# Order of the products of two layers in the routed stage of an audio tower: two and two in place of one and one

**Profile.** One profiled execution on the slowest core, in us unless ns is written; L12 is line 12 of the kernel. 1 busy time (PEld: TensorE's weight loads), 2 busy tenths in 40 slices (PEclk: granted clock), 3 DMA queues, 4 the chain that ended last, 5 costly groups with the idle time before them and its releaser, 6 DMA issues. The chain is left out here.

```text
span 3239.5 us, 54775 instructions
## 1 busy us (share of the span) xinstructions
PE 2877.7 (89%) x14948; PEld 2367.9 (73%) x14948; DVE 1994.2 (62%) x7433; ACT 1621.9 (50%) x3238; POOL 879.3 (27%) x770
## 2 busy tenths in 40 slices
PE   7999688999999889999998898999898974999997
PEld 5888577777777777777777777777777753777775
DVE  3321677777777777777777777777777752322332
ACT  2210455555555555555555555555555542555554
POOL 0000111111221111112211111122111132887887
PEclk9999899999999999999999999999999986999999
DMA  5321400000000000000000000000000005889997
GB/s 168 127 103 63 141 20 25 16 15 16 17 20 16 16 23 16 15 16 18 20 16 19 20 15 15 16 19 18 16 21 18 13 19 170 211 210 213 214 210 150
DMA packets 145338, 200.25 MB, mean 62 GB/s; under 512 B 45808, under 2 KB 120944, under 8 KB 145136
## 3 DMA queue, kind: packets, MB, share of 16 engines
q1 hardware_dynamic: 80960, 164.06, 16.6%
q0 software_dynamic: 62592, 34.19, 7.2%
q10 hardware_dynamic: 1584, 0.15, 0.0%
HBM read 140.27 MB, written 59.94 MB: 62 GB/s over the span
## 5 line engine op out<-in xcount | busy, mean ns | idle before, releaser
L855 ACT ACTIVATE a<-bank,ntau 111x221 f32<-111x221 f32 (+1 forms) x1024 | 400.0, 443 | 621.2 <-DVE ntau L1019 613.5
L1003 DVE MAX8 cand<-bank 111x8 f32<-111x221 f32 (+1 forms) x1024 | 352.8, 386 | 369.8 <-PE bank L756 350.4
L802 PE MATMUL bank<-at_full,v_full 111*128 111x222 f32 (+1 forms) x2048 | 515.6, 375 | 70.4 <-ACT at_full L876 69.9
L756 PE MATMUL bank<-k_full,q_only 128*111 128x222 f32 (+1 forms) x2048 | 501.1, 369 | 2.7 <-ACT a L855 2.7
L802 PEld LDWEIGHTS bank<-at_full,v_full 111*128 111x128 f32 (+1 forms) x2048 | 366.7, 195 | 177.6 <-ACT at_full L876 160.7
L1496 POOL DMA_INDIRECT out_T<-yrow,ids x264 | 407.0, 1542 | 156.1 <-issue 83.8
L756 PEld LDWEIGHTS bank<-k_full,q_only 128*111 128x111 f32 (+1 forms) x2048 | 375.7, 184 | 41.2 <-issue 11.8
L1006 DVE MATCH_REPLACE8 z_rest<-cand,bank 111x221 f32<-111x221 f32 (+1 forms) x1024 | 379.8, 379 | 0.0
L876 ACT ACTIVATE at_full<-bank 111x442 f32<-111x442 f32 x512 | 275.4, 538 | 204.5 <-PE bank L788 203.4
L1101 POOL DMA_INDIRECT bins<-xrow,slot_i x256 | 353.1, 1379 | 86.9 <-issue 74.9
L1010 DVE MAX8 cand<-z_rest 111x8 f32<-111x221 f32 (+1 forms) x1024 | 349.0, 383 | 37.6
(11 more groups left out here) (199 smaller groups left out, 5184.5 us busy)
## 6 DMA issues: line engine op xcount, KB each, us to landing
wb<-wblk SPq DMA_DIRECT2D x88, 768.0 KB
raw<-in_xT SPq DMA_DIRECT2D x32, 792.0 KB, 5.5
xr<-bins SPq DMA_DIRECT2D x88, 216.0 KB, 2.7
h_scratch<-stage SPq DMA_DIRECT2D x8, 888.0 KB, 4.9
h_next<-h_scratch SPq DMA_DIRECT2D x32, 222.0 KB, 6.7
h_res<-h_scratch SPq DMA_DIRECT2D x32, 222.0 KB, 2.5
out_T<-brow SPq DMA_DIRECT2D x32, 222.0 KB
wblk<-wpack SPq DMA_DIRECT2D x9, 512.0 KB, 2.9
```

What stands on the lines that cost most here:

```text
L756: last = nc.tensor.matmul(z[u % 2][0:NI[c], c * TP:(c + 1) * TP], q_only[j][p][:, q0:q0 + NI[c]], k_full[p][:, b * TP:(b + 1) * TP], start ...
L802: last = nc.tensor.matmul(y[:, b * TP:(b + 1) * TP], v_full[0:n, b, jc, cols], at_full[u % 2][0:n, jc, :], start=u == 0 and jc == 0, stop= ...
L855: last = nc.scalar.activation(a[u % 2][0:NI[c], c, 0:T], z[u % 2][0:NI[c], c * TP:c * TP + T], ACT.Relu, bias=ntau[0:NI[c], u, c:c + 1])
L1003: nc.vector.max(cd[0:NI[c], c, 0:8], zu[0:NI[c], c * TP:c * TP + T])
```

**Timings so far.**

| quantity | before |
|---|---|
| median of 3 runs | 3231.39 us (3230.75 to 3234.77) |
| the profiled execution's own time | 3241.22 us |
| its span | 3239.5 us |
| PE busy over the span | 2877.7 us (89%) |
| first-layer products of the routed stage | first start 2715.9 us, last 3217.2 us |
| PE busy in 2880 to 2920 us | 38.59 of 40 us, granted clock 1.00 |
| transfer engines' busy share there, rate | 0.88, 211 GB/s |
| one indirect add of POOL (L1496) | 1.54 us, 0.30 us between two, three in a block |
| POOL busy there | 32.22 of 40 us |

**Reference program.**

```python
t = x.reshape(-1, d)                       # d = 128
probs = softmax(t @ gate_w.T + gate_b)     # 8 experts
top_v, top_i = top_k(probs, 2)
cw = zeros_like(probs).at[arange(T)[:, None], top_i].add(top_v)
hr = gelu(einsum('td,efd->etf', t, rw1) + rb1[:, None, :])    # 512 hidden
oe = einsum('etf,edf->etd', hr, rw2) + rb2[:, None, :]
routed = einsum('etd,te->td', oe, cw)
out = shared + routed
```

**Modification.** PE makes the first-layer products 0 and 1 of block b, then the second-layer products 2 and 3 of block b-1, then both turns of rows, then the first-layer products 2 and 3 and the second-layer products 0 and 1 of block b. ACT makes yd of the block before ahead of the high part of the next block's rows, after the second gelu in place of after the third. DVE, POOL and SyncE are as before.

```diff
                     def step(b):
                         one, two = b.back(1), b.back(2)
-                        for fb in range(FB):
-                            if b.real():
-                                up_product(b, fb)
-                            if fb < FB - 1:
-                                if one.real():
-                                    dn_product(one, fb + 1)
+                        for half in range(2):
+                            for fb in (2 * half, 2 * half + 1):
+                                if b.real():
+                                    up_product(b, fb)
+                            if half == 0:
+                                for fb in (2, 3):
+                                    if one.real():
+                                        dn_product(one, fb)
+                                if two.real():
+                                    rows_out(two)
+                                if b.back(-1).real():
+                                    rows_in(b.back(-1))
                             elif b.real():
-                                dn_product(b, 0)
-                            if fb == 0 and two.real():
-                                rows_out(two)
-                            if fb == 1 and b.back(-1).real():
-                                rows_in(b.back(-1))
+                                for fb in (0, 1):
+                                    dn_product(b, fb)
...
                         for fb in range(FB):
                             if b.real():
                                 gelu(b, fb)
+                            if fb == 1 and b.back(1).real():
+                                y_out(b.back(1))
                             if fb == 1 and b.back(-1).real():
                                 x_high(b.back(-1))
-                            if fb == 2 and b.back(1).real():
-                                y_out(b.back(1))
```

**After the run.** Slower: a run takes 1.7% more time than it did.

| quantity | before | after |
|---|---|---|
| median of 4 runs | 3231.07 us (3229.0 to 3234.77) | 3284.74 us (3282.83 to 3291.74) |
| ratio, 95% interval | 1 | 1.0169 [1.0151, 1.0187] |
| span of the profiled execution | 3239.5 us | 3281.1 us |
| first-layer products (L669), first to last start | 2715.9 to 3217.2 us | 2714.8 to 3257.4 us |
| a step, mean of 75 from the starts of its first product | 5.74 us | 6.27 us |

The account below looks back on a forecast made before the run. It took a loop through the weights' transfers, about 5.7 us a block, as the bound. Weights issued later cost 25 us, POOL's end gives about 5 us back: plus 20 us, 3252 us, between 3229 and 3272 us.

Parts of the forecast that it names:

- A loop of two steps through the weights' transfer sets the pace: Weights for block b+2 are asked for in step b and must land before step b+2: 5.75 us a block.
- The earlier yd does not help, since SyncE asks for the weights only behind the rows, which wait for DVE's shares, which now wait for a later turn: SyncE's queue: yd almost 2 us earlier, but row transposes about 1.2 us later move the xr issue from +4.17 to +5.35.
- The weights go out at +6.45 in place of +5.88, which costs 25 us: SyncE's weights issue: 0.57 us later on two steps, 0.28 us a block, 25 us over 88 blocks.
- The landing stays as it was; following xr more closely "could add some more": Weights' transfer, closer behind xr in the same queue: a possible further loss, given no size.
- POOL no longer lags and gives 5 us back at the end: End of the kernel: POOL no longer lags, which gives about 5 us back.
- If the weights went out right after the earlier yd, POOL's 5.54 us a block would set the pace, at about 3218 us: Strongest opposite case: PE's waits for weights vanish, 13 us back; chance of faster by over 0.2% was 0.15.
- PE's own work is about 5.3 us a block: PE in a block of 384 rows: about 5.3 us of own work, just below the loop.

**Why the prediction was right about the direction and wrong about the size.**

The main cause: the new order pushes the rows' transfer to 1.1 us ahead of the weights' transfer in SyncE's queue (1.9 us before), and the weights then take about 1 us longer to land than with no rows close ahead (5.45 us against 4.41, means over 78 steps). With the weights issued at the same moment as in the changed kernel (+6.28 us in the step, against +6.25) but the rows' transfer behind them, the kernel took 3238.5 us in place of 3284.7: 46 us for this alone.

- *A loop of two steps through the weights' transfer sets the pace.* Right. The chain of waits in the changed kernel runs from a step's first product through the turn of rows, DVE, SyncE and the landing to the first product two steps later. PE's time in wait for the transfer rose from 17.8 to 47.4 us in 460 us. The loop's terms add up to the step: the weights go out 0.35 us later and land 0.70 us more slowly, and half of both is the 0.53 us by which a step grew, from 5.74 to 6.27 us.
- *The earlier yd does not help, since SyncE asks for the weights only behind the rows, which wait for DVE's shares, which now wait for a later turn.* Right, and shown twice. With the weights put ahead of the rows in SyncE's order the changed kernel took 3227.8 us; with DVE making the shares before it scales the turned rows, 3229.1 us. Either cut removes the whole loss, so no cost of PE's new order by itself shows; in both kernels POOL's adds set the pace, and a small one could hide behind them. SyncE's own waits in 460 us agree: 61.4 us for yd in the kernel before and none in the changed one, and 256.5 us for the ids in place of 176.4.
- *The weights go out at +6.45 in place of +5.88, which costs 25 us.* Right in kind, too large. The offset was +6.25, since the rows went out at +5.15 to +5.17 and not at +5.35; 0.35 us shared by two steps is about 15 us over 88 blocks (an estimate from these offsets). The term does not stand alone either. On the kernel before, weights issued 0.55 us later with the rows' issue kept took 3244.7 us, 12 us more, where the delay alone would give 24 us (0.55 / 2 x 88); the wider distance let them land faster, 4.40 us in place of 4.75. Between the two kernels whose rows follow the weights, +5.88 and +6.28, lie 3225.8 and 3238.5 us: 13 us, though these differ in PE's order too.
- *The landing stays as it was; following xr more closely "could add some more".* This is the step that failed: the effect was named and put at nothing in the sum, and it is the largest term. The landing rose from 4.75 to 5.45 us, which is 0.35 us a step and about 31 us over 88 blocks (an estimate from these two means), twice the 15 us of the later issue. On the kernel before, with the weights at their old +5.88 and only the rows about half a microsecond later, the time rose by 35 us to 3268.0 us. From the kernel before with its rows behind the weights (3225.8 us), 13 us for the later weights and 46 us for the rows close ahead give the 3284.7 us; 5 to 7 us of that the kernel before already paid for its rows 1.9 us ahead, which leaves the 53.7 us.
- *POOL no longer lags and gives 5 us back at the end.* Wrong, and of the 53.7 us a small part: from the start of the last first-layer product to the end of the span it is 23.7 us after and 22.3 us before.
- *If the weights went out right after the earlier yd, POOL's 5.54 us a block would set the pace, at about 3218 us.* The condition did not hold, as the weights stood behind the rows. Where the changed kernel issues the weights first, it does hold, at 5.52 us a step; that kernel took 3227.8 us, 0.2% below the kernel before. So this way to the other side was real but smaller: POOL then lagged, and 30.2 us followed the last first-layer product in place of 22.3.
- *PE's own work is about 5.3 us a block.* Somewhat low: PE was busy for 440.5 of 460 us before, 5.50 us of each 5.74. The sum did not use it.

The Trainium skill, in *DMA: Bandwidth & Descriptors*, section *Queues, rings and completion order*, says that SyncE owns one row of rings over the 16 DMA engines, and that on each of these engines the descriptors are consumed in the order of the ring. The runs here agree as far as they go: weights 1.1 to 1.3 us behind the rows land 5.4 to 5.5 us after the issue of wx, weights ahead of them 4.2 to 4.4 us, and the rows, which land 2.7 us after their issue in the kernel before (median), take 3.9 to 4.5 us where they are behind the weights.

A second reading of the traces says what the distance stands for. In the kernel before, the changed one and the one with the rows closer, the weights land 4.3 to 4.4 us after the rows have landed, at distances of 1.88, 1.10 and 1.34 us alike (means over 78 steps, from the semaphore events). Counted in the step, the rows land at +6.9, +7.9 and +7.7 us and the weights at +11.2, +12.3 and +12.0. So there the weights seem to follow the landing of the rows rather than their own issue; where the rows are 2.47 us ahead it is 4.6 us, and the weights' own issue begins to count. No run moved the rows' landing by itself. The reading also says why rows issued only 0.5 us later cost 35 us: they landed 0.8 us later, since their own landing rose from 2.8 to 3.1 us (means).

What stays open: why the rows' own landing grew there, and why the size is what it is. The rows are 216 KB, about 1.0 us at the stage's 212 GB/s, and 5.45 - 4.41 us is just that. Being later in the step is not the rows' fault by itself, since at +7.32, behind the weights, they cost little. How the rows share the engines with the weights of the block in between, which are still under way when the rows go out, and with POOL's adds was not tried.

**What to carry to other kernels.**

Where one queue issues in program order with a wait ahead of each transfer, follow each wait upstream before moving work: a result that comes earlier is worth nothing if the transfer it frees stands behind another whose wait got longer. Put the large transfer on which the next step depends ahead of the small one that has a step to spare. Price a small transfer just ahead as part of the landing; here its bytes at the stage's rate, 1.0 us, were a good measure. When a forecast names an effect in a loop that has no slack, it belongs in the sum.

**What the runs showed of the hardware.**

- Moving a 216 KB transfer from 1.88 to 1.34 us ahead of a 768 KB one, and nothing else, raised the mean landing from 4.75 to 5.52 us (in the chain from 5.19 to 5.72) and a step by 0.40 us; issued behind the large one, it left 4.36 us (4.60).
- With the small transfer 1.1 to 1.9 us ahead, the large one landed 4.3 to 4.4 us after it, whatever the distance; with it behind, the large one landed 4.8 to 4.9 us after its own issue.
- The transfer engines' busy share was 0.90 at 212 GB/s before, 0.84 at 194 GB/s in the slower changed kernel, and 0.89 at 216 GB/s in the changed kernel with the weights first: a share of 0.9 was no ceiling that forbade a faster step.
- In SyncE's queue an unused read of a table entry put 0.5 to 0.6 us ahead of the transfer behind it (rows from +4.03 to +4.55, weights from +5.90 to +6.45).
